# A top-4 expert layer on one core: one weight transfer for each tile, paddings copied within DRAM, first weights issued earlier

**Profile.** The page is one execution under the profiler, slowest core; times in us unless marked ns, Lnnn a source line. Parts: engine busy times, 40 slices in busy tenths (PEclk is TensorE's granted clock), DMA queues, the critical chain, the costliest instruction groups (busy, mean ns, idle before and its releaser), DMA issues.

```text
span 1059.9 us, 27450 instructions
## 1 busy us (share of the span) xinstructions
PE 912.2 (86%) x6880; PEld 746.2 (70%) x6881; DVE 740.3 (70%) x2490; ACT 543.0 (51%) x1925; POOL 672.4 (63%) x937
## 2 busy tenths in 40 slices
PE   3989888988889888898885589999999899899785
PEld 2777777777777777777763468878878878778543
DVE  3789888888889888988774245545545555455498
ACT  3667777677667776776551134433433434334111
POOL 1267777777677777776664166777777777777400
PEclk9999999999999999999896689999999999899998
DMA  5111111111111111111415676666676676665397
GB/s 145 50 38 37 36 34 40 36 36 34 33 40 37 35 34 36 39 36 34 142 33 77 115 210 194 186 188 198 192 205 203 196 203 193 195 187 160 134 391 268
DMA packets 129252, 123.99 MB, mean 117 GB/s; under 512 B 25884, under 2 KB 110473, under 8 KB 129090
## 3 DMA queue, kind: packets, MB, share of 16 engines
q1 hardware_dynamic: 111234, 88.64, 29.8%
q0 software_dynamic: 17472, 33.87, 9.0%
q10 hardware_dynamic: 512, 1.07, 0.9%
HBM read 83.27 MB, written 42.31 MB: 118 GB/s over the span
## 4 chain that ended last, share of the span: by engine, by line
PE 36%; issue 17%; DVE 15%; DMA 15%; POOL 10%; SPq 3%; ACTq 1%; POOLq 1%; ACT 1%; DVEq 0%
DMA x_rows<-payload,slot 12%; POOL x_rows L434 10%; PE ps L1075 6%; PE ps L1067 5%; PE ps L1069 5%; PE ps L1101 4%; PE ps L1085 4%; PE ps L1091 3%; DVE payload L746 3%; PE ps L1060 3%; DVE kvbd L672 2%; DVE moe L875 2%; PE ps L936 2%; SPq L275 1%; DVE slotf L751 1%
## 5 line engine op out<-in xcount | busy, mean ns | idle before, releaser
L448 POOL DMA_INDIRECT y_rows<-y_sb,xin x288 | 283.4, 984 | 127.5 <-issue 65.2
L434 POOL DMA_INDIRECT x_rows<-payload,slot x256 | 251.5, 982 | 133.6 <-DVE slot L757 71.4
L578 ACT ACTIVATE sg<-ps 128x128 f32<-128x128 f32 x288 | 79.9, 278 | 165.0 <-PE ps L1069 156.9
L837 DVE TENSOR_SCALAR y_sb<-ps,xin 128x128 f32<-128x128 f32 x288 | 99.9, 347 | 79.7 <-PE ps L1075 75.1
L831 DVE TENSOR_TENSOR hT<-sg,ps 128x128 f32<-128x128 f32 x288 | 82.8, 288 | 94.1 <-ACT sg L578 88.1
L936 PE MATMUL ps<-vt,pT 128*128 128x108 f32 x1024 | 145.9, 288 | 0.0
L936 PEld LDWEIGHTS ps<-vt,pT 128*128 128x128 f32 x1024 | 130.8, 200 | 11.3 <-issue 10.9
L1075 PE MATMUL ps<-w_dn,hT 128*128 x576 | 122.5, 295 | 18.3 <-issue 11.7
L1075 PEld LDWEIGHTS ps<-w_dn,hT 128*128 128x128 f32 x576 | 89.4, 196 | 48.2 <-DVE hT L831 29.8
L1067 PE MATMUL ps<-xT,moe 128*128 128x128 f32 x576 | 115.0, 282 | 0.0
L1069 PE MATMUL ps<-xT,moe 128*128 128x128 f32 x576 | 114.7, 282 | 0.0
(11 more groups left out here) (137 smaller groups left out, 1942.9 us busy)
## 6 DMA issues: line engine op xcount, KB each, us to landing
moe<-in_gu SPq DMA_DIRECT2D x288, 128.0 KB
xin<-x_rows SPq DMA_DIRECT2D x288, 65.0 KB
moe<-y_rows SPq DMA_DIRECT2D x16, 1024.0 KB, 8.6
y_rows<-y_sb,xin POOLq DMA_INDIRECT x288
x_rows<-payload,slot POOLq DMA_INDIRECT x256, 2.4
out<-x_all SPq DMA_DIRECT2D x16, 256.0 KB, 6.2
w_dn<-in_dn SPq DMA_DIRECT2D x1, 2048.0 KB
ctx_sb<-in_ctxT SPq DMA_DIRECT2D x64, 29.2 KB
```

Of the source, the lines that this page charges most:

```text
L434: nc.gpsimd.indirect_dma_start(x_rows, bass.IndirectOffsetOnAxis(ap=slot[:, v, k:k + 1], axis=0), payload[:, v, k, :], None).then_inc(sent ...
L448: nc.gpsimd.indirect_dma_start(y_rows, bass.IndirectOffsetOnAxis(ap=xin[:, u, D:D + 1].bitcast(U32), axis=0), y_sb[:, u, :], None, bounds_ ...
L837: nc.vector.tensor_scalar(y_sb[:, u % U3, :], ps_dn[u % 2][:, 0:D], xin[:, u % U3, D + 1:ROW], None, ALU.mult).then_inc(y_d[u % PER], 1)
```

**Starting point.**

| | us |
|---|---|
| median of three runs | 1063.46 |
| lowest, highest | 1060.85, 1063.74 |
| the profiled execution | 1061.56 |
| its span, first to last instruction | 1059.9 |
| mean granted TensorE clock | 0.954 |

**Reference program.**

```
x = x + tanh(g_xattn) * attention(layernorm(x), ctx)      # 16 heads, 77 context rows of 96
n = layernorm(x)                                          # 8192 tokens
scores = softmax(n @ router_w.T + router_bias);  top 4 of 32, gates made to sum to 1
expert(e, t) = (silu(gate_w[e] @ t) * (up_w[e] @ t)) @ down_w[e].T          # 128 -> 128 -> 128
out = sum over the 4 of gate * expert(e, n) + (silu(n @ sgate_w.T) * (n @ sup_w.T)) @ sdown_w.T   # hidden 512
x = x + tanh(g_ffn) * out
```

**Change tried.**

- The gate, up and down matrices of an expert stand together in one DRAM tensor, `experts`, 384 words in each of 128 partitions. SP fetches them in one transfer of 192 KB for each tile into the slot's `w_t` (18 slots x 384 words, in the tile `moe` as before). `w_dn` and its load are gone. `down` takes its matrix from the slot, at an address fixed in the code.
- PE reads no numbers any more, waits for no `t_load`, and the table's shifted part goes: 18 expert numbers for a body in place of 21, tiles from 0 in place of -3 on DVE (L800 to L818).
- A padding is a copy within DRAM from the 128 `DUMMY` rows, again in 16 pieces of 4160 B. SP and ACT wait first for the write of these rows (`t_padded` at 16), which was issued at the start. `pad` shrinks from 8 x 130 words to 130 for each partition, and with it POOL's memset and copy (L389, L391).
- For body 0 SP reads the 18 expert numbers as soon as the table has landed, issues the weights of the first nine tiles, and only then waits for paddings and scatters; then it reads the 18 row numbers, issues the rows of these nine, and weights and rows of the other nine in turn. Before, body 0 was loaded as 4 + 14 tiles with reads of their own.

The bytes for a tile go from 128 KB + 65 KB loaded and 64 KB written to 192 + 65 and 64. The number of transfers for a tile stays two loads and one scatter.

```diff
-TW = EAT + U3 + 6
-EHALF = 12
+TW = EAT + U3 + 2
+EW = 2 * H + D
...
-        w_t = moe[:, 0:U3 * 2 * H].rearrange("p (u c) -> p u c", u=U3)
-        w_dn = sb("w_dn", [128, E * D])
+        w_t = moe[:, 0:U3 * EW].rearrange("p (u c) -> p u c", u=U3)
...
         def padding(first):
-            return x_rows[bass.ds(first, 128), :].rearrange("(p r) d -> p (r d)", r=8)
+            return (x_rows[bass.ds(first, 128), :].rearrange("(p r) d -> p (r d)", r=8),
+                    x_rows[DUMMY:DUMMY + 128, :].rearrange("(p r) d -> p (r d)", r=8))
...
-                     B - 4: lambda: sp.dma_start(w[:, W_SG:], wts[:, W_SG:]).then_inc(s_moe, 16),
-                     B - 3: lambda: sp.dma_start(w_dn[:, :], dn).then_inc(s_moe, 16)}
+                     B - 4: lambda: sp.dma_start(w[:, W_SG:], wts[:, W_SG:]).then_inc(s_moe, 16)}
...
             sp.wait_ge(t_basei, 1)
+            sp.wait_ge(t_padded, 16)
             def paddings(e):
                 for first in numbers(sp, basei, 4 * e, 4, XROWS - 128):
-                    sp.dma_start(padding(first), pad[0:16, :, :].rearrange("p r d -> p (r d)")).then_inc(t_padded, 16)
+                    sp.dma_start(*padding(first)).then_inc(t_padded, 16)
...
+            def load_weights(e, u):
+                sp.dma_start(w_t[:, u, :], experts[:, bass.ds(e * EW, EW)]).then_inc(xin_in[u], 16)
+
+            def load_rows(first, u):
+                sp.dma_start(xin[:, u, :], x_rows[bass.ds(first, 128), :]).then_inc(xin_in[u], 16)
+
+            def load_tiles(j):
+                firsts = numbers(sp, tab_sb, j * TW, U3, XROWS - 128)
+                es = numbers(sp, tab_sb, j * TW + EAT, U3, E - 1)
+                for u in range(U3):
+                    need(sp, y_sent[u], 16 * j)
+                    load_weights(es[u], u)
+                    load_rows(firsts[u], u)
+
+            es = numbers(sp, tab_sb, EAT, U3, E - 1)
+            for u in range(U3 // 2):
+                load_weights(es[u], u)
             sp.wait_ge(t_padded, 16 * (PADS_SP + 1))
             sp.wait_ge(t_padded2, 16 * (E - PADS_SP))
...
-            load_tiles(0, 0, 4)
-            load_tiles(0, 4, U3)
+            firsts = numbers(sp, tab_sb, 0, U3, XROWS - 128)
+            for u in range(U3 // 2):
+                load_rows(firsts[u], u)
+            for u in range(U3 // 2, U3):
+                load_weights(es[u], u)
+                load_rows(firsts[u], u)
...
             act.wait_ge(t_basei, 1)
+            act.wait_ge(t_padded, 16)
...
-                    act.dma_start(padding(first), pad[0:16, :, :].rearrange("p r d -> p (r d)")).then_inc(t_padded2, 16)
+                    act.dma_start(*padding(first)).then_inc(t_padded2, 16)
...
-            pe.wait_ge(t_load, 16)
...
-            def down(n, u, e):
+            def down(n, u):
...
-                after(nc.tensor.matmul(ps_dn[u % 2][:, 0:D], hT[:, u % DEEP, :], w_dn[:, bass.ds(e * D, D)], start=True,
+                after(nc.tensor.matmul(ps_dn[u % 2][:, 0:D], hT[:, u % DEEP, :], w_t[:, u % U3, 2 * H:EW], start=True,
...
-                es = es0 if first else numbers(pe, tab_sb, j * TW + EAT, EHALF, E - 1)
...
-                    if u == EHALF - 3:
-                        es = es + numbers(pe, tab_sb, j * TW + EAT + EHALF, U3 + 3 - EHALF, E - 1)
...
+    experts = np.concatenate([gu.reshape(D, E, 2 * H), dn.reshape(H, E, D)], axis=2).reshape(D, E * EW)
```

More of the change, by code:

```diff
@@ L69, with build @@
 GS = 4 * GC
-def build(nc, x, ctxT, wkv, wts, vecs, consts, gu, dn, out):
+def build(nc, x, ctxT, wkv, wts, vecs, consts, experts, out):
     x_rows = nc.dram_tensor("x_rows", (XROWS, ROW), F32).ap()
@@ L156, in build @@
         adj = sb("adj", [128, E])
-        past = sb("past", [128, U3 + 3, E])
-        et = sb("et", [128, U3 + 3])
+        past = sb("past", [128, U3, E])
+        et = sb("et", [128, U3])
         valid = sb("valid", [128, U3])
@@ L166, in build @@
         tab_sb = sb("tab_sb", [1, TG * TW], I32)
-        pad = sb("pad", [128, 8, ROW])
+        pad = sb("pad", [128, ROW])
         xin = sb("xin", [128, U3, ROW])
@@ L306, in _ @@
             sp.wait_ge(s_pad, 3)
-            sp.dma_start(x_rows[DUMMY:DUMMY + 128, :], pad[:, 0, :]).then_inc(t_padded, 16)
+            sp.dma_start(x_rows[DUMMY:DUMMY + 128, :], pad[:, :]).then_inc(t_padded, 16)
             half = E * H
@@ L388, in _ @@
             nc.gpsimd.tensor_copy(dest[:, 1, :], cst[:, C_DEST:C_DEST + TOPK]).then_inc(s_dest0, 1)
-            nc.gpsimd.memset(pad[:, :, :], 0.0).then_inc(s_pad, 1)
+            nc.gpsimd.memset(pad[:, :], 0.0).then_inc(s_pad, 1)
             pool.wait_ge(s_pad, 1)
-            nc.gpsimd.tensor_copy(pad[:, :, D:D + 1].rearrange("p r o -> p (r o)").bitcast(U32),
-                                  cst[:, C_PADD:C_PADD + 1].broadcast_to([128, 8])).then_inc(s_pad, 2)
+            nc.gpsimd.tensor_copy(pad[:, D:D + 1].bitcast(U32), cst[:, C_PADD:C_PADD + 1]).then_inc(s_pad, 2)
             pool.wait_ge(s_b2g, 1)
@@ L800, in _ @@
             link(nc.vector.memset(tab[:, U3:TW], 0))
-            tnum = cst[:, C_T:C_T + U3 + 3]
-            wide = [128, U3 + 3, E]
+            tnum = cst[:, C_T:C_T + U3]
+            wide = [128, U3, E]
             link(nc.vector.tensor_tensor(past[:, :, :], tnum.unsqueeze(2).broadcast_to(wide),
@@ L1040, in shared_down @@
                                      stop=u == NS - 1).then_inc(sy_p, 1)
-            pe.wait_ge(s_moe, 32)
+            pe.wait_ge(s_moe, 16)
             pe.wait_ge(base_d, B)
@@ L1110, in body @@
                     if not (first and u < 3):
-                        down(n, u - 3, es[u])
+                        down(n, u - 3)
                     gate_up(n, u, first)
@@ L1125, in body @@
                     for u in range(U3 - 3, U3):
-                        down(n, u, es[u + 3])
-            es0 = numbers(pe, tab_sb, EAT, EHALF, E - 1)
+                        down(n, u)
             for u in range(2):
@@ L1189 @@
         "ctxT": ctxT, "wkv": wkv,
-        "wts": wts, "vecs": vecs, "consts": consts, "gu": gu, "dn": dn,
+        "wts": wts, "vecs": vecs, "consts": consts, "experts": experts,
     }
```

10 lines of the change are left out of this document (5 added, 5 removed).

**After the run.** New time over old: 0.9868, so faster.

| | before | after |
|---|---|---|
| median of four runs (lowest, highest), us | 1063.60 (1060.85, 1064.07) | 1047.94 (1046.80, 1053.49) |
| profiled execution, span | 1061.56, 1059.9 | 1048.59, 1046.8 |
| mean granted clock | 0.954 | 0.953 |

The ratio is 0.9868, with an interval of 0.9829 to 0.9908: faster by 1.3%. The forecast was 1038.4 with a range of 1031 to 1051, so the sign and the range held, and the middle was 9.5 us too low. The range of the main case A by itself, 1033 to 1044, did not hold.

What follows compares the result with a forecast made beforehand. POOL's scatters were taken to bound the expert stage, SP the change of stage. Gains of 14.6 (PE's reads), 7.6 (first scatter) and 1.0 (w_dn) sum to 23.2 off 1061.56: 1038.4 us, range 1031 to 1051.

Steps and rivals of the forecast that it cites:

- main case A: The whole forecast as summed: 1038.4 us, its own range 1033 to 1044, chance 0.62.
- PE reads no numbers: Expert stage: without reads PE's period falls to 66.9 under POOL's 69.6, winning 14.6 of POOL's 17.6 us lost.
- Rival C: Expert stage: waits for rows replace the reads, PE returns at 1.2 GHz, POOL loses 17.6 as before; 1053 us, chance 0.13.
- 64 KB more: Expert stage loads: 0.20 us more DMA per tile, 1.10 against 1.289, share 0.85; it hides.
- SP's work: SP's queue per body: 4.2 us between bodies, steps of 0.52, 22.4 us covered by POOL's 23.2 with 0.8 spare.
- Paddings: Change of stage: copied within DRAM, only issuing is left, 11.5 us, ending at 580.6 in place of 588.2.
- The table: Change of stage: the table lands at 584, bounds 582 and 586.3, and all loads stand behind SP's wait for it.
- First weights ahead: Start of expert stage: nine weight loads precede the rows; tile 4's rows at 594.2, first scatter 598.4, gain 7.6 us.
- w_dn, 1.0: At tile 512 the 2 MB load of w_dn falls away, so the scatter behind it lands sooner: 1 us, 0 to 3.
- The rest behind the last scatter: The last stage, after the expert stage, shifts unchanged.
- B: Rival at the change of stage: copies within DRAM make the paddings no faster; 1043 us, chance 0.16.
- D: Rival in the expert stage: DMA becomes the bound and the kernel slower; 1084 us, chance 0.05.

Runs made afterwards that it cites:

- e2: The changed kernel with body 0 loaded in the old order, 4 + 14 tiles, each part with both reads, no weights ahead: 1053.3 us, ratio 0.989.
- e12: The changed kernel run once more without any edit, as a repeat: 1051.5 us, ratio 0.989.
- e3: The changed kernel with PE's two number reads put back, values unused; the reads were dropped, so it ran as the changed kernel: 1052.1 us, ratio 0.988.
- e4: The changed kernel with 1 KB in place of 1.5 KB of weights per partition, down using the up matrix: 1046.1 us, ratio 0.982.
- e6: The changed kernel with the shared expert's units spread 3 + 3 + 2 over three bodies in place of 4 + 4 + 0: 1041.1 us, ratio 0.977.
- e11: The edits of e3 and e4 on the changed kernel; with the reads dropped, a second e4: 1047.0 us, ratio 0.986.
- e10: The kernel before the change with only the shared expert's units spread: 1060.6 us, ratio 0.998.
- e1: The changed kernel with the paddings taken from 16 partitions of SBUF again, all else kept: 1059.0 us, ratio 0.996.
- e5: The changed kernel with SP's number reads of a body split, nine of each kind at its start and nine in its middle: 1073.1 us, ratio 1.009.
- e8: The kernel before the change with only the paddings copied within DRAM: 1055.3 us, ratio 0.990.
- e9: The changed kernel with units spread 3, 3, 2 and body 0 loaded in the old order, rows first: 1041.5 us, ratio 0.980.
- e7: The changed kernel with units spread and SP's number reads split, the edits of e5 and e6 together: 1075.0 us, ratio 1.011.

**Why the prediction was right, and where it was not.**

*PE reads no numbers, 14.6 us: the step that failed.* POOL's loss fell by 5.9 (4.7 to 5.9 over three profiles), and even that is mostly not this term's. Of the 5.9, 5.6 lies in the first 36 tiles (7.1 to 1.5). There e2, which has no reads either but loads body 0 in the old order, still loses 5.8. So most of it goes with the early weights. In the last fourteen bodies, where PE's gaps at the reads were, the loss is 10.5 before and 9.7 to 10.2 in after, e12 and e3. What failed is the comparison of periods: "PE's period becomes 71.7 - 3.5 - 1.3 = 66.9, under POOL's 69.6. So POOL sets the pace" compares sums over three bodies. One of them has no shared work and two have four units each, so PE is well ahead of POOL in one and behind it in two (48.7 us for POOL's 46.4 in tiles 72 to 108). Such a sum holds only if the lead built up in the first survives into the others. At SP's seam it does not: it falls from 14.9 to 12.3 at tile 72 in after, and from 13.3 to 10.7 in e4 with 64 KB less, so the seam does this without the added bytes too. Of the 17.6, not 3 but 11.7 was left. e6 tests exactly this step: the same PE work and the same bytes, evenly laid out, give 69.6 and a loss of 0.4.

*Rival C* ("the reads are replaced by waits for rows") was given 0.13 and describes what is seen: waits for xin of 2 to 3 us and a return at 1.2 GHz. In the last fourteen bodies it is right in size as well; over all 17.6 it is not, since the first two bodies improved. Its 1053 lies 5 us from the measured 1047.9, A's 1038.4 lies 9.5 from it. That the range held is in part luck: it reached up to 1051 to take in the near part of C, and the gain in the first bodies, which the prediction had counted as PE's, brought the time inside. I held a lead of 8.1 us against it; that was read, from `down` to scatter, at tile 68 alone, in the body without shared work and so near the top of the swing. From transposition to scatter the same tile had 11.9, and tiles 84 to 102 of before had 7.4 to 9.1, nothing to spare. The lowest lead was the one to read. The Trainium skill (TensorE: Matmul & The Clock Gate, HAM oscillation) warns of a clock that falls in waits for DMAs. The traces agree in after, where each of the four waits of 1.9 to 3.0 us is followed by 5 to 6 us at 1.2 GHz, and in e6, whose longest wait is 1.4 and where only 1.9 us in all run slowly. But the length of the wait does not settle it: in e11 a wait of 2.99 (at 823.39) is followed by 3.3 us of it, and in e10 a gap of 1.86 ahead of `down` (at 767.37) by none, the granted clock being 1.00 from 767 to 776.

*64 KB more, "it hides".* The share was right, 0.83 in after and 0.85 in e6 for a foretold 0.85. That it hides holds in e6 and not in after, where it costs 6 to 9 us of POOL's time (with e1's smaller loss as a reason to doubt the size). The step had seen the place ("loads land up to a microsecond later. That comes out of PE's lead") and priced it at nothing.

*SP's work.* Right: the hole is 4.26 for 4.2, the steps 0.52, and e5 shows the small cover from the other side.

*Paddings.* Nearly right in the end (582.3 for 580.6, landing 2.6 us later, near the 2.3 of the scatters that I went by; they also began 1.0 earlier, so that they took 14.2 for a foretold 11.5) and right in kind: issuing is the bound, at 174 GB/s while it goes on, not the memory. The two mis-sized parts are the step, where the issue takes 0.52 and not 0.31, and the reads, which were faster than the 0.51 taken. By e8 and e1 the term alone is 8.2 and 7.5.

*The table* was to land at 584 and to hold up all loads. It landed at 581.1 (its load was issued at 578.27, 2.8 us before), and SP's own paddings, issued until 582.3, were the later of the two: the table cost nothing.

*First weights ahead.* "Free only while paddings still land" was the right condition, and it was not met: the last padding landed about 584.9 (582.3 + 2.6), while the nine loads went out from 584.07 to 589.1. They stand in front of the rows on SP, and by e2 and e9 they cost 2.1 to 3.0 us at the first scatter. Later they save POOL 3.7 to 5. First scatter: 599.0 for a foretold 598.4, and here two errors cancel. Tile 4's rows went out at 592.9, 1.3 earlier than the foretold 594.2, but the scatter came 6.1 us behind them and not 4.2. In after the chain starts at tile 0, which PE turns at 592.91 after a wait of 9.66 us, and until 596.6 PE runs at 1.2 GHz:

```profile
592.91 0.47 PE L1073 MATMUL ps<-cst,xin 128*128 128x128 f32 x1 [9.66 <-DMA xin<-x_rows]
```

So tile 4's rows no longer set the first scatter; that it came out near 598.4 is luck. Of the gain at the first scatter 1.0 is the earlier end of routing; the seam gave 6.0 of 7.6.

*w_dn, 1.0.* The profile of after has it to the tenth, and that proves nothing: the end of routing varies by 6.1 us (567.0 to 573.1) between profiles of kernels that all leave out `w_dn`.

*The rest behind the last scatter, unchanged*: 66.2 for 66.4.

*B and D.* The paddings did get faster, and the DMA is not the bound at a share of 0.83. Both fell.

Sum: 13.1 of 23.2 in the profiles. Of the missing 10.1, 8.7 is in PE's term and 1.6 in the seam (the 0.2 of the rest stands against them), and most of the 5.9 that PE's term did bring belongs with the early weights.

**What stays open.** The cost of PE's reads by themselves in the layout of 4 + 4 + 0 was not measured, as e3 lost its reads. If losses add up, e8 to e2 says the reads are worth about as much as the bytes cost, 6 to 9; that is an inference. Where the rest of e1's smaller loss comes from is open, and by what way the bytes act, and what moves the end of routing.

**What to carry to other kernels.**

An engine that is faster than the bound on average is not faster in each stretch: compare the two body by body, and follow the lead between them, since it is capped above by when loads go out and below by the length of the chain. Look where in the stage a gain sits before you credit it to a term. If the lead swings, spread the uneven work before anything else; only then is a saving on that engine, or a transfer that "hides", worth anything like what the sums say. And a read of numbers into registers that nothing uses may not run, so look for it in the trace before its price is believed.

**What the runs showed of the hardware.**

- **A read just behind a loop's branch can be dear.** Nine numbers take SP 0.76 to 0.80 us in the middle of a body and 1.93 to 1.94 at its head (e5; 748/1418/2149 ns over 62 reads). Eighteen at the head take 1.45. Halving the reads made the body longer. Why nine are slower there than eighteen is open.
- **Reads of SBUF into registers were slower while paddings left SBUF.** Four fill counts cost ACT 1252 ns (median) and SP 974 before, while paddings left SBUF from partitions 0 to 15, and 314 and 354 after; e1 has 1460 and 947 again, e10 1328 and 1050, e8 314 and 368. Part of what the copies within DRAM won is this: 4 x 0.94 = 3.8 us on ACT's side. Whether the shared partitions do it or the busier DMA engines (0.96 before, 0.73 in after) no run separates.
- **Copies within DRAM of 16 pieces of 4160 B** take 0.52 us to issue and 2.6 us to land, and 174 GB/s in all from two queues that have other things to do as well.
- **POOL's pace of 1.289 us for a scatter of 128 rows doesn't move** between a DMA share of 0.70 and of 0.85.
- **One result, that of tile 209, reaches POOL late.** In after it was written at 875.91 and POOL was free at 876.49, and yet:

```profile
875.51 0.98 POOL L461 DMA_INDIRECT y_rows<-y_sb,xin  x1 [0.30 <-issue]
879.12 0.98 POOL L461 DMA_INDIRECT y_rows<-y_sb,xin  x1 [2.62 <-DVE y_sb L851]
```

That is 2.3 us over the usual 0.30. The same 2.3 us stand at the same tile in e2, e3, e5, e8 and e12, 1.6 to 1.8 in before, e4, e7 and e10, 0.6 and 0.4 in e1 and e11, and nothing in e6 and e9. It is not a pause of POOL's own: in all twelve kernels that show it this scatter starts 3.20 or 3.21 us after DVE has written the result, where POOL's other waits end 0.86 after. In e6 and e9 POOL comes to it 7.0 and 5.6 us after the result, and nothing is lost: enough lead hides it. It is a fifth of what after still loses. Its cause was not found.
